# The last chunk's shared experts and choices placed among the last tiles: a gated cross-attention block with a mixture of experts

## The chip, the cores and the metric

The kernel runs on one core of one Trainium2 chip. The metric is the device time of one execution in microseconds (us). The profile names the core's engines PE (TensorE, matrix products; PEld is its weight load), DVE (VectorE), ACT (ScalarE), POOL (GpSimd) and SP (SyncE, which here only starts transfers). SPq, ACTq and POOLq are the transfers that these three engines start.

## The reference

```python
x = x + tanh(g_xattn) * xattn(layernorm(x), ctx, ctx, mask)      # 128 x 64 tokens of width 128, 16 heads
x = x + tanh(g_ffn) * ffn(layernorm(x))
# ffn, for each of the 8192 tokens xt:
scores = softmax(xt @ gate_w.T); top_vals, idx = top_k(scores, 2)     # 8 experts, 2 chosen
for each chosen expert e, xs = xt * its score:
    h  = silu(xs @ w1[e].T + b1[e])
    y += (h @ w2[e].T + b2[e]) * (xs @ w3[e].T + b3[e])
z = silu(xt @ sw1.T) * (xt @ sw2.T) @ sw3.T                           # shared experts, 256 wide
return y + z
```

All data is float32. The routed experts and the shared experts add to the same rows of the output.

## The kernel before

The 8192 tokens are 16 chunks (`NC`) of 512. A software pipeline of `STEPS` steps works on four chunks at once: in step `s`, chunk `c0 = s` gets its projections and first scores, `c1 = s - 1` its attention, `c2 = s - 2` the output projection, the second layernorm, the gate and the first product of the shared experts (`shared_first(c2, 0)`), and `c3 = s - 3` the rest of the shared experts (`shared_second`, `shared_first(c3, 1)`, `z`, `z_add`), the choice of two experts (`top_two`) and the scatter of its rows. The order of the operations in a step is written out by hand, for each engine.

Chunks 0 to 14 are routed. Their rows are scattered by POOL into bins in HBM (`scatter`, L572), one bin for each expert, in four groups of chunks: 0 to 3, 4 to 7, 8 to 11, and 12 to 14. Each group is then worked off in tiles of 256 rows of one expert, 88 tiles in all (`TILES`): 0 to 22, 23 to 45, 46 to 68, and 69 to 87. For a tile SP loads the rows (`rows_load`, `xr`, L416, a ring of 4) and the expert's weights (`weights_load`, `wt`, L427, a ring of 6); PE transposes the rows (`tile_x` L1449, or `tile_rows` L1459 after the loop), makes the first product (`tile_up` L1540, `tile_first` L1467) and the second ones (`tile_down` L1547 and L1549, `tile_second` L1486 and L1488); ACT copies (L777) and applies the silu (L783); DVE adds the biases (`x32`, L1148 or L1224); POOL (L599) or DVE (L1249) multiplies to `yr`; SP stores it (L436). When a group's last tiles are stored, POOL gathers each chunk's two result rows for each token (`gather`, L591, eight for a chunk, into `yg` or, for the chunks whose place `k` in the order is 9 to 12, into `pr`), and DVE adds them to the chunk (`combine`, L1137), which SP stores (L405).

The loop gives a step six slots (`SLOTS`) for tiles; the table `TILE_AT` says which tile starts in which slot. The tiles that the loop doesn't reach come after it. Their transposes and products have two banks each in turn (`bank_x`, `bank_x2`), since attention no longer needs them; the product `yr` is DVE's; and from tile `WEIGHTS_LOADED` on, `w2`, `w3` and their biases are read from tables that hold all eight experts (`w_all`, `b_all`, 1 MB each, in the place of `qexp`), so that ACT then loads only `w1` and `b1` (L792, 64.5 KB in place of 320.5 KB). A third table, `w_first` (516 KB, in the place of `kexp`), is for chunk 15.

Chunk 15 isn't routed: all eight experts work on all its rows, in ten units (`unit(u)`): transpose for expert `u` (L1499), first product for expert `u - 1` (L1509), second ones for expert `u - 2` (L1519, L1522), and `all_down` on DVE (L1230, L1234, L1237). `UNIT_AFTER` says behind which tile a unit stands. With `STEPS = 19` the constants are: the loop leaves off at tile `DOWN` = 70 (PE's second products), `SUMMED` = 69 (DVE), `WEIGHTS_LOADED` = 75; units 0 to 3 stand behind tiles 72, 76, 80 and 84, and units 4 to 9 behind tile 87. The combines after the loop are those of chunk 6 behind tile 70, 7 behind 74, 8 behind 78, 9 behind 82, 10 and 11 behind 86, 12 behind unit 7, 13 and 14 behind unit 9.

SP starts the three tables just ahead of its part of the last step:

```python
sp.wait_ge(p_s, at(NC, CB, 0))
sp.dma_start(w_first, w_up.rearrange("p (e n) -> p e n", e=E)).then_inc(s_table, 16)
sp.dma_start(w_all, w_rows.rearrange("p (k e) -> p k e", k=2)).then_inc(s_table, 16)
sp.dma_start(b_all, b_rows.rearrange("(k e) -> k e", k=2).partition_broadcast(P)).then_inc(s_table, 16)
step(STEPS - 1)
```

A semaphore orders the work between engines; within an engine, and in SP's list of transfers, all is in program order, so that what stands behind a waiting instruction waits too.

Of the kernel before, what the change touches and what calls it, by code (L numbers as in the profile page):

```python
# [17 lines left out]
E = 8  # L18
P = 128
CHUNK = 512  # L20
NC = B * S // CHUNK
CB = CHUNK // S
# [80 lines left out]
def at(chunk, per_chunk, k):  # L103

    return chunk * per_chunk + k
# [6 lines left out]

STEPS = NC + 3


def live(c):
# [15 lines left out]


UNITS = E + 2
UNIT_AFTER = [min(DOWN + 2 + 4 * u, TILES - 1) for u in range(UNITS)]


def units(t):  # L140

    return [u for u in range(UNITS) if UNIT_AFTER[u] == t]

# [11 lines left out]
def build(nc, x, ctxT, mask, g_x, g_f, wqT, wkT, wvT, woT, bq, bk, bv, bo, gateT, wcat, b_rows, w_rows, w_up, sw1T,  # L155
          sw2T, sw3T, consts, out):
    with ExitStack() as ctx:
# [3 lines left out]
        def sem(name):  # L161
            return ctx.enter_context(nc.semaphore(name))
# [125 lines left out]


        late = [c for k in sorted(COMBINE_AT) if k >= STEPS - 2 for c in COMBINE_AT[k]]  # L290
        early = [c for c in late if GROUP_OF[c] + 1 < len(GROUPS)]
        last_group = [c for c in late if GROUP_OF[c] + 1 == len(GROUPS)]

        def late_chunks(t):

            return [c for i, c in enumerate(early) if min(SUMMED + 1 + 4 * i, TILES - 2) == t]

        def late_by_unit(u):

            return [c for i, c in enumerate(last_group) if min(UNITS - 3 + 2 * i, UNITS - 1) == u]  # L300


        b_all = qexp[:, 0, :, :, :].rearrange("p b g s -> p (b g s)").rearrange("p (k e) -> p k e", k=2)
        w_all = qexp[:, 1, :, :, :].rearrange("p b g s -> p (b g s)").rearrange("p (k e) -> p k e", k=2)
        w_first = kexp[:, :, :, :].rearrange("p r g n -> p (r g n)")[:, 0:E * (P + 1)].rearrange("p (e n) -> p e n", e=E)
        s_table = sem("tables_of_all_experts_loaded")
        TABLES_LOADED = 3 * 16
        LAST_ROW = P + 1

        def all_xT(e):  # L310
# [67 lines left out]
        def _(sp):  # L378
# [50 lines left out]
            def tile_store(t):  # L429
# [4 lines left out]
                else:  # L434
                    sp.wait_ge(v_mul, t - SUMMED + 1)
                sp.dma_start(ybin[g][j * T:(j + 1) * T, :].rearrange("(a p) d -> p a d", p=P),  # L436
                             yr[:, t % 3, :, :]).then_inc(stored(t)[0], 16)

            def step(s):
                q = SLOTS * s  # L440
                if s == 0:
# [23 lines left out]
                    store(c)  # L465
                if live(s - 1):
                    load_residual(s - 1)
                if q + 2 in TILE_AT:
                    weights_load(TILE_AT[q + 2])
                if q - 5 in TILE_AT:  # L470
# [6 lines left out]
                    weights_load(TILE_AT[q + 3])  # L477
                if q + 1 in TILE_AT:
                    rows_load(TILE_AT[q + 1])
                if q + 2 in TILE_AT:  # L480
                    rows_load(TILE_AT[q + 2])
                if q + 3 in TILE_AT:
# [11 lines left out]
                sp.dma_start(dst, src).then_inc(s_back, 16)  # L494
            for s in range(STEPS - 1):
                step(s)
            sp.wait_ge(p_s, at(NC, CB, 0))
            sp.dma_start(w_first, w_up.rearrange("p (e n) -> p e n", e=E)).then_inc(s_table, 16)
            sp.dma_start(w_all, w_rows.rearrange("p (k e) -> p k e", k=2)).then_inc(s_table, 16)
            sp.dma_start(b_all, b_rows.rearrange("(k e) -> k e", k=2).partition_broadcast(P)).then_inc(s_table, 16)  # L500
            step(STEPS - 1)
            rows = ROWS_LOADED
            for t in range(STORED, TILES):
                while rows < min(t + 6, TILES):
                    rows_load(rows)
                    rows += 1
                tile_store(t)
                for c in late_chunks(t):
                    store(c)
            for u in range(UNITS):  # L510
                for c in late_by_unit(u):
                    if u == UNITS - 1 and c == last_group[-1]:
                        sp.wait_ge(v_dall, E)
                        sp.dma_start(out[NC - 1].rearrange("p (t d) -> p t d", t=CT),
                                     part[:, (NC - 1) % PARTS, :, :]).then_inc(s_st[NC - 1], 16)
                    store(c)
            for c in range(NC):
                sp.wait_ge(s_st[c], 16)
# [142 lines left out]
        def _(act):  # L661
# [264 lines left out]
            for t in range(SIGMOID, TILES):  # L926
                while turned < min(t + 2, TILES):
                    tile_x(turned)
                    turned += 1
                tile_h(t)  # L930
                while weights < min(t + 5, TILES):
                    weights_load(weights)
                    weights += 1
                if t == DOWN + 1:
                    all_rows(0)
                for u in units(t - 1):
                    unit(u)
# [5 lines left out]
        def _(dve):  # L943
# [313 lines left out]
            for t in range(SUMMED, TILES):  # L1257
                if t == WEIGHTS_LOADED:
                    dve.wait_ge(s_table, TABLES_LOADED)
                if t < WEIGHTS_LOADED:  # L1260
                    tile_x3_x2(t)
                else:
                    tile_last_x3_x2(t)
                tile_out(t)
                for c in late_chunks(t):
                    combine(c)
                for u in units(t):
                    unit(u)
                    if t == TILES - 1:
                        for c in late_by_unit(u):  # L1270
                            combine(c)
# [3 lines left out]
        def _(pe):  # L1275
# [226 lines left out]
            def all_up(e):  # L1502
                pe.wait_ge(a_dx, e + 1)
                if e:
                    pe.wait_ge(a_dh, e)
                else:
                    pe.wait_ge(s_table, TABLES_LOADED)
                    pe.wait_ge(v_norm, at(NC, 2, 0))
                pe.matmul(ps[:, PVB, :], w_first[:, e, 0:P], all_xT(e)[:, :], start=True, stop=True).then_inc(p_dup, 1)  # L1509

# [145 lines left out]
            for t in range(DOWN, TILES):  # L1656
# [6 lines left out]
                while up < min(t + 2, TILES):  # L1663
                    tile_first(up)
                    up += 1
                tile_second(t)
                for u in units(t):
                    unit(u)

# [56 lines left out]
```

## Time and profile before

| | |
|---|---|
| runs before, us | 721.06, 718.2, 721.08; median 721.06 |
| the profiled execution, us | 718.86, of which the span from the first to the last instruction is 717.0 |
| busy share of the span | PE 86%, PEld 69%, DVE 68%, ACT 64%, POOL 53% |
| mean granted clock of TensorE | 0.944 of full speed |
| transfers | 105.92 MB, mean 148 GB/s |
| the chain that ended last, by engine | PE 68%, issue 8%, DVE 8%, ACT 6%, POOL 5%, DMA 3% |

The shares are means over stages that differ. For a change at the end of the kernel, the stretches from 560 us on are what counts: there the page's slices show PE at 7, 8, 6, 5, 7, 9, 7, 5, 0 tenths, where most of those before stand at 9.

### The profile page before, as it was taken

The numbers are of one execution on the slowest core, as the hardware profiler recorded it, in microseconds if no ns is written. First come the engines' busy times: TensorE is split into PE (matmuls) and PEld (weight loads), VectorE is DVE, ScalarE is ACT, GpSimd is POOL, SyncE is SP. The second block draws the span as 40 slices with busy tenths as digits, with TensorE's granted clock in tenths as the row PEclk, the third lists the DMA queues.
The fourth block names the chain that finished last, engine by engine and source line by source line (L and its number), as shares of the span: only waits on it lengthen the run. The fifth ranks groups of instructions, "written<-read, shape, count | busy, mean of one in ns | idle before, by whom it ended". The sixth has DMA issues, their size and how long they took to land.

```text
span 717.0 us, 19435 instructions
## 1 busy us (share of the span) xinstructions
PE 617.0 (86%) x6856; PEld 498.2 (69%) x6856; DVE 486.2 (68%) x1361; ACT 460.3 (64%) x834; POOL 380.2 (53%) x431
## 2 busy tenths in 40 slices
PE   3589998998999999989999999899998786579750
PEld 1466676775878787878788888687877665567540
DVE  1555777868877676767776878878776642357871
ACT  5267788787877778767787777677846241265410
POOL 2001446355262727262577686757777561477473
PEclk9588999999999999999999999999999977899995
DMA  3737506324644545425446465275555466586222
GB/s 96 248 112 280 187 24 211 131 82 169 190 129 121 159 123 156 123 83 156 148 134 185 134 189 141 74 208 155 146 162 149 127 168 222 163 215 182 92 63 73
DMA packets 92063, 105.92 MB, mean 148 GB/s; under 512 B 10816, under 2 KB 60736, under 8 KB 91712
## 3 DMA queue, kind: packets, MB, share of 16 engines
q1 hardware_dynamic: 72208, 68.75, 32.0%
q10 hardware_dynamic: 12080, 20.19, 8.0%
q0 software_dynamic: 7680, 15.74, 7.7%
q8 instruction: 56, 0.92, 0.5%
q14 instruction: 39, 0.32, 0.2%
HBM read 62.18 MB, written 42.47 MB: 146 GB/s over the span
## 4 chain that ended last, share of the span: by engine, by line
PE 68%; issue 8%; DVE 8%; ACT 6%; POOL 5%; DMA 3%; ACTq 1%; SPq 0%; POOLq 0%; DVEq 0%
PE ps L1296 8%; PE ps L1282 7%; PE ps L1374 7%; PE ps L1321 4%; PE ps L1540 4%; PE ps L1547 4%; PE ps L1437 4%; PE ps L1419 4%; PE ps L1427 4%; PE ps L1549 4%; POOL yg L591 3%; PE ps L1353 3%; PE ps L1366 2%; PE ps L1449 2%; PE ps L1343 2%
## 5 line engine op out<-in xcount | busy, mean ns | idle before, releaser
L572 POOL DMA_INDIRECT xbin<-xs,idx x120 | 117.8, 981 | 44.0 <-issue 32.0
L1112 DVE TENSOR_REDUCE smax<-ps 128x8 f32<-128x512 f32 x128 | 87.3, 682 | 42.1 <-PE ps L1374 42.0
L591 POOL DMA_INDIRECT yg<-ybin,idy x88 | 86.8, 986 | 23.4 <-issue 21.2
L599 POOL TENSOR_TENSOR yr<-x 128x256 f32<-128x256 f32 x69 | 50.9, 740 | 89.0 <-DVE x L1148 84.1
L679 ACT ACTIVATE prT<-ps 128x512 f32<-128x512 f32 x128 | 76.0, 594 | 33.0 <-PE ps L1282 32.9
L1117 DVE TENSOR_TENSOR pr<-ps,smax 128x512 f32<-128x512 f32 x128 | 88.5, 691 | 4.4
L1282 PE MATMUL ps<-cst,pr 128*128 128x128 f32 x512 | 80.4, 280 | 2.6 <-ACT prT L679 2.6
L530 POOL TENSOR_TENSOR ve<-mv,eps_s 128x4 f32<-128x4 f32 x32 | 6.4, 198 | 142.3 <-DVE mv L975 142.2
L783 ACT ACTIVATE hb<-ps,wt 128x256 f32<-128x256 f32 x88 | 41.6, 472 | 55.6 <-PE ps L1540 47.8
L1282 PEld LDWEIGHTS ps<-cst,pr 128*128 128x128 f32 x512 | 58.9, 142 | 24.6 <-issue 17.7
L1374 PEld LDWEIGHTS ps<-kexp,qexp 64*128 64x128 f32 x1024 | 72.0, 199 | 1.9
L1374 PE MATMUL ps<-kexp,qexp 64*128 64x128 f32 x1024 | 71.6, 282 | 0.0
L777 ACT ACTIVATE xc<-ps 128x256 f32<-128x256 f32 x88 | 33.5, 382 | 59.0 <-PE ps L1449 49.7
L1148 DVE TENSOR_TENSOR x<-ps,wt 128x512 f32<-128x512 f32 x75 | 51.4, 685 | 29.0 <-PE ps L1549 20.7
L673 ACT ACTIVATE pr<-pr 128x1024 f32<-128x1024 f32 x64 | 67.4, 1054 | 5.3 <-DVE pr L1117 5.2
L1296 PEld LDWEIGHTS ps<-vexp,prT 128*64 128x64 f32 x2048 | 62.5, 138 | 8.3 <-issue 6.9
L1296 PE MATMUL ps<-vexp,prT 128*64 128x18 f32 x2048 | 65.4, 212 | 0.2 <-ACT prT L679 0.2
L1547 PE MATMUL ps<-wt,xc 128*128 128x128 f32 x280 | 46.8, 292 | 8.4 <-DVE x L1148 8.4
L1540 PE MATMUL ps<-xc,wt 128*128 128x256 f32 x142 | 48.7, 427 | 3.7 <-ACT hb L783 2.1
L702 ACT ACTIVATE qexp<-ps,bqm,cst 128x512 f32<-128x512 f32 x64 | 46.2, 780 | 6.3 <-PE ps L1337 6.3
L1547 PEld LDWEIGHTS ps<-wt,xc 128*128 128x128 f32 x280 | 40.5, 200 | 12.4 <-issue 8.3
L1549 PE MATMUL ps<-wt,hb 128*128 128x128 f32 x280 | 44.9, 285 | 0.0
(162 smaller groups left out, 1299.0 us busy)
## 6 DMA issues: line engine op xcount, KB each, us to landing
wt<-in_wcat SPq DMA_DIRECT2D x75, 320.5 KB, 3.1
xbin<-zero ACTq DMA_DIRECT2D x8, 2304.0 KB, 12.4
xr<-xbin SPq DMA_DIRECT2D x88, 128.0 KB, 2.9
ybin<-yr SPq DMA_DIRECT2D x88, 128.0 KB, 3.0
xin<-in_x SPq DMA_DIRECT2D x16, 256.0 KB, 3.5
cT<-in_ctxT SPq DMA_DIRECT2D x16, 256.0 KB
part<-in_x SPq DMA_DIRECT2D x16, 256.0 KB, 3.8
out<-part SPq DMA_DIRECT2D x16, 256.0 KB, 2.6
```

Source lines behind the costliest of these rows:

```text
L572: pool.indirect_dma_start(out=xbin[GROUP_OF[r] % 2], out_offset=bass.IndirectOffsetOnAxis(ap=idx[:, r, j // 2, i:i + 1], axis=0), in_=xs[: ...
L591: pool.indirect_dma_start(out=gathered(c)[:, j // 2, i, :], out_offset=None, in_=ybin[GROUP_OF[c]], in_offset=bass.IndirectOffsetOnAxis(ap ...
L673: act.activation(p2, p2, ACT.Exp).then_inc(a_exp, 1)
L679: act.activation(prT[:, b % 4, :, :].rearrange("p g q -> p (g q)"), ps[:, PTB, :], ACT.Copy).then_inc(a_pt, 1)
L1112: dve.reduce_max(smax[:, r, :], s4, AX.X).then_inc(v_max, 1)
L1117: dve.tensor_tensor(part_of, s4.rearrange("q (b a) k -> q b a k", b=2), bc(smax[:, r, :].rearrange("q (b a) -> q b a", b=2), 3, S), ALU.su ...
L1282: last = pe.transpose(ps[:, PTB, g * P:g * P + P], pr[:, b, g, :], ident)
L1296: last = pe.matmul(ps[S * j:S * j + S, PVB, col:col + w], prT[:, one, g, S * j:S * j + S], vexp[:, n % 2, BURST * i + one, g, w * j:w * j ...
L1374: last = pe.matmul(o[:, b % 2, :, pair, :], qexp[S * r:S * r + S, m % 2, b, 2 * pair:2 * pair + 2, :].rearrange("f m q -> f (m q)"), kexp[ ...
L1540: pe.matmul(ps[:, TA, T:2 * T], w1(t), xc[:, t % 4, :], start=True, stop=True).then_inc(p_g, 1)
L1547: pe.matmul(ps[:, TB, P * i:P * i + P], xc[:, t % 4, P * i:P * i + P], w3(t), start=True, stop=True)
L1549: last = pe.matmul(ps[:, TB, T + P * i:T + P * i + P], hb[:, t % 2, P * i:P * i + P], w2(t), start=True, stop=True)
```

## The change

The loop has one step less (`STEPS = 18`). What the last step did beside tiles, the rest of the shared experts for chunk 15 and its choice of experts, is put among the tiles after the loop, on PE, ACT and DVE. The six tiles whose stages stood in that step are worked like the others after the loop, with two banks in turn, their product `yr` on DVE, and six more tiles (69 to 74) with `w2`, `w3` and biases from the tables. The constants become `DOWN` = 64, `SUMMED` = 63, `WEIGHTS_LOADED` = 69. Units 0 to 3 now stand behind tiles 74, 78, 82 and 86, units 4 to 9 again behind tile 87. The combines after the loop: chunk 5 behind tile 64, 6 behind 68, 7 behind 72, 8 behind 76, 9 behind 80, 10 behind 84, 11 behind unit 5, 12 behind unit 7, 13 and 14 behind unit 9. `w_all` is loaded in the middle of what is now the last step, `b_all` later in it, between the rows of two tiles, and `w_first` after the store of tile 64, with a semaphore of its own.

```diff
-STEPS = NC + 3
+STEPS = NC + 2
...
-UNIT_AFTER = [min(DOWN + 2 + 4 * u, TILES - 1) for u in range(UNITS)]
+LATE_BEHIND, LATE_EVERY = 6, 4
+UNIT_AFTER = [min(DOWN + 10 + 4 * u, TILES - 1) for u in range(UNITS)]
...
+        tile_of_late = []
+        for c in late:
+            g = GROUP_OF[c]
+            ready = FIRST_TILE[g] + NT[g] - 1 + LATE_BEHIND
+            tile_of_late.append(max([ready, SUMMED + 1] + [t + LATE_EVERY for t in tile_of_late[-1:]]))
+        by_unit = [c for c, t in zip(late, tile_of_late) if t > TILES - 2]
...
-        TABLES_LOADED = 3 * 16
+        s_first = sem("up_weights_of_all_experts_loaded")
+        TABLES_LOADED = 2 * 16
...
+            def load_table(dst, src):
+                sp.wait_ge(p_s, at(NC, CB, 0))
+                sp.dma_start(dst, src).then_inc(s_table, 16)
...
                     load_residual(s - 1)
+                if s == STEPS - 1:
+                    load_table(w_all, w_rows.rearrange("p (k e) -> p k e", k=2))
                 if q + 2 in TILE_AT:
                     weights_load(TILE_AT[q + 2])
...
                     rows_load(TILE_AT[q + 1])
+                if s == STEPS - 1:
+                    load_table(b_all, b_rows.rearrange("(k e) -> k e", k=2).partition_broadcast(P))
                 if q + 2 in TILE_AT:
                     rows_load(TILE_AT[q + 2])
...
-            sp.wait_ge(p_s, at(NC, CB, 0))
-            sp.dma_start(w_first, w_up.rearrange("p (e n) -> p e n", e=E)).then_inc(s_table, 16)
-            sp.dma_start(w_all, w_rows.rearrange("p (k e) -> p k e", k=2)).then_inc(s_table, 16)
-            sp.dma_start(b_all, b_rows.rearrange("(k e) -> k e", k=2).partition_broadcast(P)).then_inc(s_table, 16)
             step(STEPS - 1)
...
                 tile_store(t)
+                if t == STORED + 1:
+                    sp.dma_start(w_first, w_up.rearrange("p (e n) -> p e n", e=E)).then_inc(s_first, 16)
...
 # ACT
-                if t == DOWN + 1:
+                if t == DOWN + 2:
+                    shared(NC - 1, 1)
+                if t == DOWN + 9:
                     all_rows(0)
...
 # DVE
                 tile_out(t)
+                if t == SUMMED:
+                    top_two(NC - 1)
+                if t == DOWN:
+                    shared(NC - 1, 0)
+                if t == DOWN + 2:
+                    shared(NC - 1, 1)
+                    weights_of_all(NC - 1)
+                if t == DOWN + 3:
+                    z_add(NC - 1)
...
 # PE
-                    pe.wait_ge(s_table, TABLES_LOADED)
+                    pe.wait_ge(s_first, 16)
...
                 tile_second(t)
+                if t == DOWN:
+                    shared_second(NC - 1, 0)
+                if t == DOWN + 1:
+                    shared_first(NC - 1, 1)
+                if t == DOWN + 2:
+                    shared_second(NC - 1, 1)
+                if t == DOWN + 3:
+                    z(NC - 1)
                 for u in units(t):
                     unit(u)
```

## Rows read from the trace of the kernel before

**Rows 1.** Windows of two stretches: length, busy time, granted clock, DMA share, GB/s.

```profile
590.00:622.40 32.40, 20.63 (x96) 16.16 (x96) 8.79 (x17) 5.83 (x14) 7.72 (x9) 0.79 0.58 193
622.40:674.20 51.80, 43.04 (x296) 35.70 (x294) 36.04 (x65) 28.67 (x70) 35.95 (x37) 1.00 0.68 185
```

**Rows 2.** DMA view, 560 to 640 us: the tables, median us to landing.

```profile
qexp<-in_w_rows SPq DMA_DIRECT2D x1, 1024.0 KB, 7.9
qexp<-in_b_rows SPq DMA_DIRECT2D x1, 1024.0 KB, 11.1
```

**Rows 3.** Timeline of SP: start, us, queue and line, what is started.

```profile
569.03 0.36 SPq L405 DMA_DIRECT2D out<-part  x1
574.24 0.34 SPq L427 DMA_DIRECT2D wt<-in_wcat  x1
...
588.66 0.43 SPq L500 DMA_DIRECT2D qexp<-in_b_rows  x1
589.84 0.40 SPq L416 DMA_DIRECT2D xr<-xbin  x1
```

**Rows 4.** Timeline of PE, transposes of a tile's rows in the loop.

```profile
579.18 0.69 PE L1449 MATMUL ps<-cst,xr 128*128 128x128 f32 x2 [2.33 <-DMA xr<-xbin]
...
590.04 0.38 PE L1449 MATMUL ps<-cst,xr 128*128 128x128 f32 x2
...
600.08 0.69 PE L1449 MATMUL ps<-cst,xr 128*128 128x128 f32 x2 [3.78 <-DMA xr<-xbin]
...
617.32 0.69 PE L1449 MATMUL ps<-cst,xr 128*128 128x128 f32 x2 [3.97 <-DMA xr<-xbin]
```

**Rows 5.** Waits of SP, 590 to 622.4 us: total, times, longest.

```profile
SPq L427 <- DVE x L1148: 14.2, 4, 8.4
```

**Rows 6.** Groups by line, 590 to 622.4 us: busy us, mean ns, idle before.

```profile
L1437 PE MATMUL ps<-sw_s,sh 128*128 128x128 f32 x16 | 2.9, 361 | 0.0
...
L1427 PE MATMUL ps<-x2T,sw_s 128*128 128x512 f32 x4 | 2.2, 626 | 0.0
```

**Rows 7.** Timeline of PE after the loop.

```profile
623.87 0.61 PE L1486 MATMUL ps<-wt,xc 128*128 128x128 f32 x4
...
659.65 0.60 PE L1499 MATMUL ps<-cst,xs 128*128 128x128 f32 x4
...
662.74 0.38 PE L1459 MATMUL ps<-cst,xr 128*128 128x128 f32 x2
...
667.90 0.71 PE L1486 MATMUL ps<-qexp,xc 128*128 x4 [1.19 <-DVE x L1224]
```

**Rows 8.** Timeline of DVE.

```profile
588.35 0.18 DVE L1028 TENSOR_REDUCE lsum<-lexp 128x4 f32<-128x32 f32 x1
...
590.29 0.69 DVE L1148 TENSOR_TENSOR x<-ps,wt 128x512 f32<-128x512 f32 x1 [0.19 <-DVE topi L1038]
...
662.94 1.29 DVE L1230 TENSOR_TENSOR xin<-ps,qexp 128x512 f32<-128x512 f32 x2 [0.39 <-PE ps L1522]
...
666.96 0.69 DVE L1224 TENSOR_TENSOR x<-ps,qexp 128x512 f32<-128x512 f32 x1 [0.83 <-PE ps L1488]
...
669.56 3.13 DVE L1137 SCALAR_TENSOR_TENSOR part<-pr,tgf,part 128x512 f32<-128x512 f32 x4
673.03 0.69 DVE L1224 TENSOR_TENSOR x<-ps,qexp 128x512 f32<-128x512 f32 x1 [0.34 <-issue]
673.75 0.42 DVE L1249 TENSOR_TENSOR yr<-x 128x256 f32<-128x256 f32 x1
```

**Rows 9.** The gathers' line: duration ns least, median and most, from 574 us on.

```profile
L591 POOL DMA_INDIRECT yg<-ybin,idy x40: 940/945/1401, 575.0 to 706.7; - x40
```

**Rows 10.** Timeline of POOL, gathers before and after the wait for the last tile.

```profile
587.35 1.13 POOL L591 DMA_INDIRECT yg<-ybin,idy  x1
...
676.28 1.02 POOL L591 DMA_INDIRECT pr<-ybin,idy  x1 [6.68 <-DMA ybin<-yr]
...
706.65 0.94 POOL L591 DMA_INDIRECT yg<-ybin,idy  x1 [0.30 <-issue]
```

More of the change, by code:

```diff
@@ L290, in build @@
         late = [c for k in sorted(COMBINE_AT) if k >= STEPS - 2 for c in COMBINE_AT[k]]
-        early = [c for c in late if GROUP_OF[c] + 1 < len(GROUPS)]
-        last_group = [c for c in late if GROUP_OF[c] + 1 == len(GROUPS)]
+        tile_of_late = []
[4 more added lines that the diff above has]
+        by_unit = [c for c, t in zip(late, tile_of_late) if t > TILES - 2]
         def late_chunks(t):
-            return [c for i, c in enumerate(early) if min(SUMMED + 1 + 4 * i, TILES - 2) == t]
+            return [c for c, at_tile in zip(late, tile_of_late) if at_tile == t and t <= TILES - 2]
         def late_by_unit(u):
-            return [c for i, c in enumerate(last_group) if min(UNITS - 3 + 2 * i, UNITS - 1) == u]
+            return [c for i, c in enumerate(by_unit) if min(max(UNITS - 3 + 2 * (i - len(by_unit) + 3), 1), UNITS - 1) == u]
         b_all = qexp[:, 0, :, :, :].rearrange("p b g s -> p (b g s)").rearrange("p (k e) -> p k e", k=2)
@@ L510, in _ @@
             for u in range(UNITS):
+                if u == UNITS - 1:
+                    sp.wait_ge(v_dall, E)
+                    sp.dma_start(out[NC - 1].rearrange("p (t d) -> p t d", t=CT),
+                                 part[:, (NC - 1) % PARTS, :, :]).then_inc(s_st[NC - 1], 16)
                 for c in late_by_unit(u):
[L512 to L515, printed above, removed]
                     store(c)
```

## The prediction

> **What bounds the kernel now.** The page came first: its slices show PE near full until about 560 us and poor from there, so the end was read by stretches. The loop's last step runs from 590.04 us, when PE turns the first tile of the step [rows 4], to about 622.4 us; the tiles behind the loop run to the last product `yr` (673.75 + 0.42 = 674.2 us) [rows 8]; then come the last gathers. In the last step no engine is busy for two thirds of its 32.4 us: PE 20.6 (part of it at the low level of its clock, mean 0.79), DVE 8.8, ACT 5.8, POOL 7.7 [rows 1]. So this stretch is bound by waits. The view of PE's waits and SP's own tell which. The three tables are started just ahead of the step (the last at 588.66); the rows of tile 68, started 1.2 us behind them at 589.84, reach PE at 600.08, after 3.78 us of idle PE [rows 3, 4]: the tables take 7.9 and 11.1 us to land [rows 2], and the rows stand behind them in SP's list. Then SP itself stands for 14.2 us in `weights_load`, which needs a buffer that DVE frees with an older tile [rows 5], with the loads of rows behind it: PE turns the rows of tile 70 only at 617.32, again after 3.97 us of waiting for them [rows 4]. The reader is to see a ring of waits (weights, rows, products, weights), with one bank for each kind of product, and without attention to fill the gaps.
>
> The tiles behind the loop go better: second products of tile 70 at 623.87 and of tile 87 at 667.90 [rows 7], 17 tiles with four units in 44.0 us, PE busy for 43.0 of 51.8, clock 1.00 [rows 1]. The end is a fixed chain: POOL waits 6.68 us for the store of tile 87, starts 24 gathers from 676.28 to 706.65, one in (706.65 - 676.28)/23 = 1.32 us [rows 10]; the last combine and store end the span at 717.0. That is 717.0 - 674.2 = 42.8 us from the product of tile 87 to the end. Whatever brings that product forward brings the end forward, as long as POOL is free by then.
>
> **The change part by part.** The loop before the last step is as it was, so both kernels stand at 590.04 with tile 63 done on PE.
>
> *Six tiles.* What is left to do up to tile 70 is six tiles' worth. Their pace behind the loop: 44.0 us over 17 tiles, of which four units are part. A full unit takes PE 662.74 - 659.65 = 3.09 us [rows 7]; units 0 and 1 are one and two thirds of a unit's parts, so I count 2.6 units, 8.0 us, and (44.0 - 8.0)/17 = 2.12 us for a tile. Counting all four as full gives 1.86, none 2.59: these are the bounds. I take 2.12: six tiles 12.7 us (11.2 to 15.5). The turn from the loop to the tail (two transposes, a copy, a first product ahead of the second products of tile 64) I put at 1.6 us, an estimate from instructions of 0.4 to 0.7 us each [rows 4, 8].
>
> *Shared experts and choices.* PE: three products (two `shared_second`, one `shared_first`), where the four instructions of two of them took 2.2 us, and `z`, 2.9 us at the low clock [rows 6]. That is 3.3 + 2.9 = 6.2 us at most, and 4.4 with `z` at about half of it and some overlap (4 to 6). They were in the old step too, so only their place is new. DVE: `top_two` is 588.35 to 590.29, 1.9 us [rows 8]; all else that DVE did in the old step is 8.8 us with six `x32` of 0.69 [rows 1, 8], so 4.7 us of shared, weights, `z_add` and one combine. With that, six tiles' products `yr` (0.42 each, formerly POOL's) and one more combine (3.13/2 = 1.6 [rows 8]), DVE has 4.1 + 2.5 + 4.7 + 1.6 + 1.9 = 14.8 us against PE's 17: it doesn't bound, but each small piece stands between `x32` of one tile and the next, and PE waits for some: 1.5 us (0 to 5). ACT does two silus as before, inside its 5.8 us of work [rows 1]: hidden. Together tile 70 stands at 590.0 + 1.6 + 12.7 + 4.4 + 1.5 = 610.2 where it stood at 623.9: 13.7 us earlier (17.1 with the lower bounds, 5.8 with the upper ones).
>
> *Tiles 69 to 74 from the tables.* PE and DVE read a row number first. The trace shows 0.34 us of such an issue gap on DVE [rows 8]; I charge 0.3 us for each of the five that lie behind tile 70: 1.5 us lost (0 to 3). The weights from HBM for six tiles shrink from 320.5 to 64.5 KB, 1.5 MB less in a stretch whose DMA share is 0.68 [rows 1]: nothing I can bank, since no wait there names the weights.
>
> *Before the last tile.* Today DVE makes two combines of 3.13 us ahead of `x32` of tile 87 (673.03), though PE began its products at 667.90 [rows 7, 8]. They now stand elsewhere, but unit 3 comes to stand right ahead of tile 87: PE 3.09 us, then `all_down` on DVE, 662.94 to 666.96 [rows 8], 4.0 us with the gap. From the start of PE's products of tile 87 to its `yr`: now 674.2 - 667.9 = 6.3 us, then some 0.2 + 4.0 + 0.7 + 0.4 = 5.3: 1.0 us gained.
>
> *The tables.* `w_all` goes out behind the store at 569.03; the next transfer is held until 574.24 by a wait on DVE [rows 3], so 1 MB has 5 us of an idle list. Its 7.9 us to landing was taken in a crowd of three [rows 2]; if it lasted as long alone, 2.9 us of it would lie on the rows of tile 64, for which PE already waits 2.33 us at 579.18 [rows 4]. I take 0 (0 to 3). `b_all` goes out at some 582 us ahead of the rows of tiles 66 and 67, needed 8 us later: cover 8 us against 11.1 in the crowd, 0 taken (0 to 3). `w_first` is needed by unit 1, 14 tiles on: hidden.
>
> *POOL's gathers.* POOL no longer stands behind six products. From 587.35 [rows 10] it has 6 gathers of chunk 6, 8 of chunk 7 and 32 of chunks 8 to 11. At 0.945 us plus the issue, at most 1.32 each [rows 9, 10], these are 46 x 1.32 = 60.7 us; chunk 7 waits for the combine of chunk 5 (behind tile 64), chunk 8 for that of chunk 6 and the store of tile 68 (both some 608), so 608 + 32 x 1.32 = 650. The last product is expected at 674.2 - 13.2 = 661: 11 us of cover. If tiles came much faster, this would be the next bound.
>
> *A port.* The six products moved to DVE read two SBUF tensors while POOL gathers. The gathers' line shows 945 ns in the median and 1401 at most [rows 9], with the products of 19 tiles already on DVE. The Trainium skill, page "SBUF — State Buffer", section "Who interferes with whom", says that a DVE instruction with two SBUF inputs locks out a GpSimd instruction that reads SBUF. By that rule each moved product could hold a gather for its 0.42 us, 2.5 us in all, within the 11 us of cover; by the row nothing. The sum is the same by both.
>
> Sum: -13.7 + 1.5 - 1.0 = -13.2 us. The span goes from 717.0 to 703.8, and with the 1.86 us that lie around it (718.86 - 717.0) to 705.7. The profiled execution is 2.2 us under the median of the runs (721.06), 0.7 over the lowest.
>
> **The rivals.**
>
> 1. *As summed*, 705.7; by itself 702 to 710. Chance 0.66.
>
> 2. *PE works at its own pace* from 590 on: waits nothing, tiles at 1.86, no loss at the tables: -17.1 - 1.0 = -18.1, 700.8; with some of the tail's waits gone too, 697 to 702. For it: the two banks, rows loaded five tiles ahead. Against: in the tail PE is idle for 8.8 of 51.8 us today [rows 1]. Chance 0.13.
>
> 3. *The small pieces add up instead of overlapping*: each of PE, ACT and DVE waits for the next at the shared products, and tiles go at 2.59: -5.8 + 1.5 - 1.0 = -5.3, 713.6; 710 to 715. For it: shared_first and shared_second use one bank and pass PE, ACT and DVE by turns. Chance 0.14.
>
> 4. *Nothing gained*: gathers run later than I count, at the longest 1.40 + 0.3 = 1.7 us each, so that POOL is ready at 608 + 54 = 662 and then takes 24 x 1.7 for the last ones, 9.1 us more than now at 1.32; -13.2 + 1 + 9.1 = -3.1, 715.8; 715 to 718. Against: the median is 945 ns beside the same DVE work [rows 9]. Chance 0.03.
>
> 5. *Slower: the tables lie on the path of chunk 15.* `w_all` ahead of the rows of tile 64 and `b_all` ahead of those of 66 and 67, behind which everything in the last step stands in PE's order. Each wholly exposed costs its landing, 7.9 + 11.1 = 19.0 us [rows 2]: 705.7 + 19.0 = 724.7. It decides from 13.2 us of exposure on. For it: the rows of tile 68 did just that [rows 3, 4], and those of tile 64 have no slack. Against: the 5 us and 8 us of cover. The Trainium skill, page "DMA: Bandwidth & Descriptors", section "Queues, rings and completion order", says that descriptors of one row's ring are consumed in ring order, so rows started behind a table wait for it. By this rule the delay is what is left of the table when the rows start, 3 us at each place; the trace's 10 us for tile 68 agree in kind. Chance 0.04.
>
> **How the numbers follow.** Predicted 705.7. The range takes in case 1 and the greater part of 2 and 3: 698 to 713 leaves out the lower edge of 2 (0.03), the upper part of 3 (0.06), and 4 and 5 (0.07), under 2 in 10. 0.5% is 3.6 us, about what a measurement of this kernel can tell from no change: faster (below 717.5) 0.93, same 0.03, slower 0.04.
>
> **What would show it.** In the new trace: tile 64's second products at 591 to 593 and tile 70's near 610; no PE wait of over 2 us for `xr` behind 590; the granted clock 1.00 from 590 on, where it fell to a mean of 0.79; `yr` of tile 87 near 661; POOL done with chunk 11 before 652 and idle until the last store; 24 gathers and 42.8 us to the end, as now. Wrong would make it: `xr` waits at 576 to 596 longer than 2.33 us (the tables), DVE's `combine` waiting for a gather ahead of a tile, tiles above 2.6 us, or a clock that falls again.

## The result, and the profile after

| | before | changed |
|---|---|---|
| runs, us | 721.06, 718.2, 721.08, 717.84 | 702.93, 702.64, 700.9, 701.93 |
| median, us | 719.63 | 702.28 |
| ratio, 95% interval | | 0.9758, 0.9724 to 0.9791 |
| profiled execution: us, span | 718.86, 717.0 | 702.93, 701.1 |
| mean granted clock | 0.944 | 0.972 |
| transfers, MB | 105.92 | 104.36 |

The change makes the kernel 17.3 us faster by the medians. The prediction was 705.7 with a range of 698 to 713; it is 3.4 us too slow. The gain itself was forecast as 13.2 us, 4.1 too small: the sum started from the profiled execution, which is a little under the median before. The profiled executions differ by 15.9 us of span, and that is what the traces can explain.

In the changed kernel's trace the windows view (columns as in [rows 1]) shows the stretch behind the loop. Until 610 us PE is busy for 18.6 of 20 us, where it was busy for 20.6 of 32.4 in the old last step:

```profile
590.00:610.00 20.00, 18.64 (x122) 15.26 (x120) 14.81 (x42) 7.97 (x20) 13.71 (x14) 0.98 0.75 216
610.00:622.40 12.40, 10.11 (x60) 8.76 (x60) 7.03 (x12) 6.55 (x18) 9.48 (x10) 0.86 0.75 199
```

The timeline of PE gives the landmarks: the rows of tile 64, the second products of tiles 63 (still in the loop), 64, 65 (with a shared product between) and 70, the one wait that is left, and tile 87:

```profile
581.63 0.44 PE L1472 MATMUL ps<-cst,xr 128*128 128x128 f32 x2 [2.66 <-DMA xr<-xbin]
...
590.46 0.74 PE L1570 MATMUL ps<-wt,xc 128*128 128x128 f32 x4
...
592.93 0.61 PE L1509 MATMUL ps<-wt,xc 128*128 128x128 f32 x4
...
593.82 1.02 PE L1450 MATMUL ps<-x2T,sw_s 128*128 128x512 f32 x2
...
595.34 0.61 PE L1509 MATMUL ps<-wt,xc 128*128 128x128 f32 x4
...
607.85 0.61 PE L1509 MATMUL ps<-qexp,xc 128*128 x4
...
613.15 0.44 PE L1482 MATMUL ps<-cst,xr 128*128 128x128 f32 x2 [1.97 <-DMA xr<-xbin]
...
615.79 0.64 PE L1482 MATMUL ps<-cst,xr 128*128 128x128 f32 x2
...
652.64 0.61 PE L1509 MATMUL ps<-qexp,xc 128*128 x4
```

DVE has `all_down` of unit 3 right ahead of tile 87, and the product of that tile ends at 658.3:

```profile
655.19 1.14 DVE L1251 SCALAR_TENSOR_TENSOR part<-xin,w_out,part 128x128 f32<-128x128 f32 x4
657.16 0.69 DVE L1238 TENSOR_TENSOR x<-ps,qexp 128x512 f32<-128x512 f32 x1 [0.83 <-DVE part L1251]
657.89 0.42 DVE L1263 TENSOR_TENSOR yr<-x 128x256 f32<-128x256 f32 x1
```

POOL is done with the gathers of chunk 11 at 651.5, waits for tile 87 and then gathers as before:

```profile
650.57 0.95 POOL L603 DMA_INDIRECT pr<-ybin,idy  x1 [0.30 <-issue]
660.40 1.05 POOL L603 DMA_INDIRECT pr<-ybin,idy  x1 [8.87 <-DMA ybin<-yr]
...
690.71 0.95 POOL L603 DMA_INDIRECT yg<-ybin,idy  x1 [0.30 <-issue]
```

The two 1 MB tables, in the DMA view of 560 to 640 us, land sooner than in the burst of [rows 2]:

```profile
qexp<-in_w_rows SPq DMA_DIRECT2D x1, 1024.0 KB, 6.5
qexp<-in_b_rows SPq DMA_DIRECT2D x1, 1024.0 KB, 5.3
```

For a ledger I cut the end of every trace at three landmarks: A from the second products of tile 63 to those of tile 70, B from there to those of tile 87, C from there to the end of that tile's `yr`, D from there to the end of the span.

| us | tile 63 at | A | B | C | D | span |
|---|---|---|---|---|---|---|
| before | 589.0 | 34.9 | 44.0 | 6.3 | 42.8 | 717.0 |
| changed | 590.5 | 17.4 | 44.8 | 5.7 | 42.8 | 701.1 |

The difference of 15.9 us is A (-17.5), B (+0.8), C (-0.6) and a start that is 1.5 us later. This last is not shown to be an effect of the change: over the twelve runs below, some with 19 steps and some with 18, tile 63 stands anywhere from 587.3 to 590.1 us.

### The profile page after: what moved, and what is told of

It reads as the page before. It is cut to its first block, busy times and chain, and to the rows that moved or that the text cites. A ratio compares the mean times of both kernels' runs of the same rounds, so it can differ in the third digit from the quotient of the medians.

```text
span 701.1 us, 19489 instructions
## 1 busy us (share of the span) xinstructions
PE 611.6 (87%) x6856; PEld 493.4 (70%) x6856; DVE 488.6 (70%) x1367; ACT 460.6 (66%) x834; POOL 377.4 (54%) x425
## 2 busy tenths in 40 slices
DMA packets 92064, 104.36 MB, mean 149 GB/s; under 512 B 10816, under 2 KB 61504, under 8 KB 91712
## 4 chain that ended last, share of the span: by engine, by line
PE 71%; DVE 10%; issue 5%; ACT 5%; POOL 4%; DMA 4%; ACTq 1%; SPq 1%; DVEq 0%; POOLq 0%
PE ps L1319 8%; PE ps L1305 7%; PE ps L1397 7%; PE ps L1344 5%; PE ps L1563 4%; PE ps L1570 4%; PE ps L1442 4%; PE ps L1460 4%; PE ps L1450 4%; PE ps L1572 4%; PE ps L1389 3%; PE ps L1376 3%; PE ps L1366 2%; PE ps L1472 2%; PE ps L1417 2%
## 5 line engine op out<-in xcount | busy, mean ns | idle before, releaser
L611 POOL TENSOR_TENSOR yr<-x 128x256 f32<-128x256 f32 x63 | 46.1, 734 | 66.9 <-DVE x L1162 62.6
L795 ACT ACTIVATE hb<-ps,wt 128x256 f32<-128x256 f32 x88 | 41.6, 473 | 46.2 <-PE ps L1563 40.3
L1162 DVE TENSOR_TENSOR x<-ps,wt 128x512 f32<-128x512 f32 x69 | 47.3, 685 | 11.0 <-PE ps L1572 6.5
L1570 PE MATMUL ps<-wt,xc 128*128 128x128 f32 x256 | 41.4, 285 | 6.2 <-DVE x L1162 6.2
L1563 PE MATMUL ps<-xc,wt 128*128 128x256 f32 x130 | 43.4, 416 | 1.9 <-issue 1.0
L603 POOL DMA_INDIRECT pr<-ybin,idy x32 | 32.7, 1021 | 18.3 <-issue 9.5
L1570 PEld LDWEIGHTS ps<-wt,xc 128*128 128x128 f32 x256 | 35.5, 192 | 9.5 <-issue 6.7
```

The costliest lines, as they stand in the source:

```text
L603: pool.indirect_dma_start(out=gathered(c)[:, j // 2, i, :], out_offset=None, in_=ybin[GROUP_OF[c]], in_offset=bass.IndirectOffsetOnAxis(ap ...
L1162: dve.tensor_tensor(x32[:, t % 2, :, :, :], ps[:, bank_x2(t), :].rearrange("p (k a d) -> p k a d", k=2, a=TP), b32(t), ALU.add).then_inc(v ...
L1563: pe.matmul(ps[:, TA, T:2 * T], w1(t), xc[:, t % 4, :], start=True, stop=True).then_inc(p_g, 1)
L1570: pe.matmul(ps[:, TB, P * i:P * i + P], xc[:, t % 4, P * i:P * i + P], w3(t), start=True, stop=True)
```

## The experiments

Times are medians, with the ratio to the kernel before that was run on the same chip and its 95% interval. What a kernel changes is given against the kernel before (19 steps) or the changed one (18 steps).

### The tables alone

```diff
 # the kernel before: SP, step 17
+                if s == STEPS - 2:
+                    load_table(w_all, ...)      # behind load_residual
+                if s == STEPS - 2:
+                    load_table(b_all, ...)      # behind rows_load(TILE_AT[q + 1])
 # SP, behind the loop
+                if t == STORED + 1:
+                    sp.dma_start(w_first, ...).then_inc(s_first, 16)
-            (the three loads ahead of the last step)
```

> The kernel before (19 steps) with only the three tables moved: the 1 MB table of w2 and w3 in the middle of step 17, the biases' table between the rows of two tiles in step 17, the 516 KB table after the store of tile 70. Theory (the ring of waits in the last step, not the tables, costs the time): the wait of PE for the rows of tile 68 (3.78 us) and its low clock behind it go, but SP still waits in weights_load ahead of rows; 3 to 6 us faster than before, 714 to 717 us. Rival (the tables' burst is the whole cause): 13 to 17 us faster. Rival (the tables delay the rows in step 17 as much as they did in step 18): no change or slower.

Measured: 711.46 us, 0.9894 (0.9846 to 0.9942), against a median of 718.1. A fell from 34.9 to 27.4. In the timeline of PE the wait for the rows of tile 68 is gone and the one for tile 70 is still there, with the low clock behind it (0.69 us for the two transposes of a tile, which take 0.38 elsewhere):

```profile
588.77 0.66 PE L1554 MATMUL ps<-wt,xc 128*128 128x128 f32 x4
...
609.42 0.69 PE L1456 MATMUL ps<-cst,xr 128*128 128x128 f32 x2 [4.16 <-DMA xr<-xbin]
...
616.18 0.61 PE L1493 MATMUL ps<-wt,xc 128*128 128x128 f32 x4
```

So the tables' place is worth more than I expected (7.5 us in A, 3 to 6 forecast), and not the 13 of the rival. B is 44.5, 0.4 above before.

### The burst in the changed kernel

```diff
 # the changed kernel: SP
-                (the loads of w_all and b_all in the step, of w_first behind tile 64)
             step(STEPS - 1)
+            sp.dma_start(w_first, ...).then_inc(s_first, 16)
+            load_table(w_all, ...)
+            load_table(b_all, ...)
```

> The changed kernel (18 steps) with the three tables started in one burst behind SP's last step, where the kernel before had them. Theory (shortening the loop is the gain, the tables' places a small one): the rows of tile 68 to 70 come late once, 4 to 8 us slower than the changed kernel, 706 to 710 us, still 10 us faster than before. Rival (the tables' places are the gain): back to 715 us or more. Rival (they are hidden anyway): within 1 us of the changed kernel.

Measured: 708.09 us, 0.9844 (0.9788 to 0.9901). A is 25.3 in place of 17.4: 7.9 us, about what the tables alone gave, from the other side. That is the theory's 4 to 8 us. PE waits for the first rows that are started behind the burst:

```profile
590.06 1.01 PE L1567 MATMUL ps<-wt,xc 128*128 128x128 f32 x4
...
602.74 0.69 PE L1479 MATMUL ps<-cst,xr 128*128 128x128 f32 x2 [5.30 <-DMA xr<-xbin]
...
615.37 0.61 PE L1506 MATMUL ps<-qexp,xc 128*128 x4
```

### SP's order alone

```diff
 # the kernel before: SP's last step, each load of rows ahead of a load of weights,
 # and the stores of tiles one by one between them
+                rows_load(TILE_AT[q - 2]); weights_load(TILE_AT[q - 1]); tile_store(TILE_AT[q - 7])
+                rows_load(TILE_AT[q - 1]); weights_load(TILE_AT[q]); tile_store(TILE_AT[q - 6])
...
+                rows_load(TILE_AT[q + 3]); weights_load(TILE_AT[q + 4]); tile_store(TILE_AT[q - 2])
```

> The kernel before with only the order of SP's list in its last step changed: each load of rows ahead of the load of weights that waits for DVE, tables in one burst as before. Theory (SP's order is half of the ring): PE no longer waits 3.97 us for the rows of tile 70, 4 to 7 us faster than before, 713 to 716 us; the wait for the rows of tile 68 behind the tables stays. Rival (one bank for each product sets the pace of the step whatever SP does): under 2 us faster.

Measured: 713.59 us, 0.9929 (0.9898 to 0.996). A is 30.4, 4.5 us less than before. The wait behind the tables stays, that for tile 70 is gone:

```profile
587.52 0.61 PE L1570 MATMUL ps<-wt,xc 128*128 128x128 f32 x4
...
599.10 0.69 PE L1472 MATMUL ps<-cst,xr 128*128 128x128 f32 x2 [4.32 <-DMA xr<-xbin]
...
617.88 0.61 PE L1509 MATMUL ps<-wt,xc 128*128 128x128 f32 x4
...
621.16 0.44 PE L1482 MATMUL ps<-cst,xr 128*128 128x128 f32 x2 [2.22 <-DMA xr<-xbin]
```

The last line is a new wait, for the rows of tile 73 behind the loop. B is 46.4, 2.3 us more than before, so that of the 4.5 us only 2.2 are left at tile 87. In this trace tile 63 also stands 1.5 us earlier than before, which isn't the edit's, so the 4.5 us between the medians are too high as a price of the order.

### One bank for the second products

```diff
 # the changed kernel
-    return SC1 if t >= DOWN and (t - DOWN) % 2 == 0 else TB
+    return SC1 if t >= DOWN + 6 and (t - DOWN) % 2 == 0 else TB
...
+                if t < DOWN + 6:
+                    pe.wait_ge(v_x32, t)
+                else:
+                    pe.wait_ge(v_x32, t - 1)
```

> The changed kernel with only one bank for the second products of tiles 64 to 69: each tile's products on PE wait until DVE has read those of the tile before. Theory (two banks make the pace of 1.6 us a tile): DVE reads a tile in 0.7 us and does small pieces between, so PE waits 0.7 to 1.5 us for each of six tiles, 4 to 8 us slower than the changed kernel, 706 to 710 us. Rival (DVE is done in time anyway, the second bank is worth nothing): within 1.5 us of it.

Measured: 701.5 us, 0.9756 (0.9709 to 0.9804): no slower. A is 17.7 against 17.4. The one wait on DVE that PE has for it (the changed kernel has none there) is 0.29 us:

```profile
597.37 0.68 PE L1511 MATMUL ps<-wt,xc 128*128 128x128 f32 x4 [0.29 <-DVE x L1162]
```

My theory fell here. In the changed order the second bank of these products is worth nothing: between two tiles' second products stand a transpose, a first product and, here, a shared product, and DVE has read the bank by then. The second bank of the transposes and first products (`bank_x`) was not tried.

### Both mends in the old last step

```diff
 # the kernel before, with the edits of "the tables alone" and of "SP's order alone"
```

> The kernel before (19 steps) with both edits of earlier runs: tables in three places (alone 7.6 us at its own runs) and rows ahead of weights in SP's last step (alone 5.1). Theory (the last step is slow by its waits for rows and the low clock that follows them, not by being a step of the loop): the two add up, 11 to 14 us faster than before, 704 to 707 us, most of what the change gives. Rival (the step's single banks and POOL's products hold it): no more than 9 us faster, 709 us or more.

Measured: 709.65 us, 0.9896 (0.9806 to 0.9986). In A the two add up: 23.3, 11.6 us less than before, where they gave 7.5 and 4.5 alone. In the time they don't: it is 7.8 us by the medians, where 11 to 14 were expected and the rival said no more than 9. 2.4 us are given back in B (46.4), where PE waits 3.06 us for the rows of tile 74. The run with SP's order alone gives back as much, and the run with the tables alone only 0.4, so most of this comes with SP's new order and not with the place of `w_first`, which is started at 615.86, behind these rows. They are started at 613.25 and take some 5 us to arrive, while the share of the DMA engines is 0.94 to 1.11 from 613 to 619 us. SP's start and three lines of PE:

```profile
613.25 0.38 SPq L417 DMA_DIRECT2D xr<-xbin  x1
```

```profile
588.84 0.88 PE L1577 MATMUL ps<-wt,xc 128*128 128x128 f32 x4
...
612.10 0.61 PE L1516 MATMUL ps<-wt,xc 128*128 128x128 f32 x4
...
618.49 0.44 PE L1489 MATMUL ps<-cst,xr 128*128 128x128 f32 x2 [3.06 <-DMA xr<-xbin]
```

A is still 5.9 us above the changed kernel's. In this step PE waits for DVE ahead of `tile_down` (columns: total, times, longest):

```profile
PE ps L1577 <- DVE x L1178: 2.8, 3, 1.3
```

Here some tiles' second products stand close behind each other with one bank, in an order made to be filled with attention.

### The 19 steps mended further

```diff
 # as the last one, and
-                while rows < min(t + 6, TILES):
+                while rows < min(t + 7, TILES):
-                if t == STORED + 1:
+                if t == STORED + 3:
```

> The kernel before (19 steps) with tables in three places, rows ahead of weights in SP's last step, and behind the loop rows one tile earlier and the 516 KB table two tiles later. Theory (the waits for rows explain 11.7 us of the step and the 3.6 us given back behind it; the order of the step itself costs 5.7 us): 705 to 707 us, which stays 5 us or so above the changed kernel with rows one tile earlier (699.8). Rival (the loop's step costs nothing once rows are in time): 702 us or less.

Measured: 707.42 us, 0.984 (0.9812 to 0.9869), 0.4 above the range of the theory and far from the rival's 702. B is 44.7, so most of what was given back is regained (0.7 above before); A is 22.4, with the products of tile 63 at 589.25 and of tile 70 at 611.65:

```profile
589.25 0.61 PE L1577 MATMUL ps<-wt,xc 128*128 128x128 f32 x4
...
611.65 0.61 PE L1516 MATMUL ps<-wt,xc 128*128 128x128 f32 x4
```

That is 5 us more than with 18 steps, and this trace says what they are. In this stretch PE waits for no rows and the granted clock is 1.00, but PE is idle for 5.1 of the 22.4 us; in the changed kernel it is idle for 0.9 of 17.4. Besides the same 2.8 us for DVE as in the last run, PE waits for ACT, which has to empty the one bank of a tile's first product before the next:

```profile
PE ps L1570 <- ACT hb L813: 1.3, 2, 0.7
```

So 4.1 of the 5 us are idle time of PE, most of it in such waits inside the old step.

### Units where they stood before

```diff
 # the changed kernel
-UNIT_AFTER = [min(DOWN + 10 + 4 * u, TILES - 1) for u in range(UNITS)]
+UNIT_AFTER = [min(DOWN + 8 + 4 * u, TILES - 1) for u in range(UNITS)]
-                if t == DOWN + 9:
+                if t == DOWN + 7:
                     all_rows(0)
```

> The changed kernel with units 0 to 3 behind tiles 72, 76, 80 and 84, as before the change, in place of 74, 78, 82 and 86. Theory (a unit right ahead of tile 87 costs DVE's all_down, 4 us, minus what PE needs anyway): the product of tile 87 comes 0.5 to 2 us earlier against its second products on PE, total 0 to 2 us faster than the changed kernel, hardly to be told in the times, to be read in the trace. Rival (units one tile behind a combine hold DVE longer, and the move cost nothing): 0 to 1 us slower.

Measured: 702.67 us, 0.978 (0.9706 to 0.9854): not to be told from the changed kernel in the times. In the trace C is 3.3 in place of 5.7, and B 45.5 in place of 44.8. So a unit right ahead of tile 87 costs 2.4 us there. B is 0.7 more, which is less than the 1.3 us by which B differs between two traces of the changed kernel (see its second run below).

### Rows one tile earlier

```diff
 # the changed kernel: SP behind the loop
-                while rows < min(t + 6, TILES):
+                while rows < min(t + 7, TILES):
```

> The changed kernel with the rows of a tile started one tile earlier behind the loop (six tiles ahead of the store in place of five). Theory (what is left of the ring: the rows of tile 74 stand behind the store of chunk 6, PE waits 1.97 us for them and then runs 5 us at the low clock, which costs 2.5 us more): this wait goes, 3 to 5 us faster than the changed kernel, 697.5 to 699.5 us. Rival (the wait moves to another tile or to ACT): under 1.5 us.

Measured: 699.79 us, 0.9733 (0.9662 to 0.9804). B is 41.8 in place of 44.8, and PE has no wait for rows behind 590 us. That is 3.0 us in the trace, 1.7 against the second trace of the changed kernel (B 43.5), and 2.5 in the medians of two sets of runs: at or under the lower end of the 3 to 5 us that were expected.

### Units late

```diff
 # the changed kernel
-UNIT_AFTER = [min(DOWN + 10 + 4 * u, TILES - 1) for u in range(UNITS)]
+UNIT_AFTER = [min(DOWN + 16 + 4 * u, TILES - 1) for u in range(UNITS)]
```

> The changed kernel with units 0 and 1 behind tiles 80 and 84 and all others behind tile 87, so that no all_down stands ahead of the last tile. Theory (the end is the product of tile 87 plus a fixed 42.8 us of POOL's gathers, during which DVE and PE have 8 to 10 us to spare): tile 87 5 to 7 us earlier, 695 to 698 us. Rival (the gathers of chunk 11 end at 651.5 us, and POOL is the bound): not more than 8.9 us can be gained. Rival (DVE's units now end behind the gathers): no faster than the changed kernel.

Measured: 694.87 us, 0.9655 (0.9583 to 0.9727). That is 7.4 us by the medians of two sets of runs, of which the trace shows 3.7 in B and C and 3.2 in an earlier start, which isn't the edit's; so 7.4 is too high. C is 2.7, but B 44.1, hardly less than with four units in it: without them PE runs into the rows (total, times, longest, of the waits in 590 to 650 us).

```profile
PE ps L1482 <- DMA xr<-xbin: 7.9, 4, 3.0
```

### Units late and rows early

```diff
 # the edits of the last two together
```

> The changed kernel with both edits of earlier runs: units 0 and 1 behind tiles 80 and 84 and the others behind tile 87 (alone 694.9 us), rows started one tile earlier (alone 699.8). In the trace of the first PE still waits some 8 us for rows between tiles 70 and 87, as the units no longer fill those gaps. Theory: these waits go, and POOL, which was idle for 5.5 us ahead of the last tile's gathers, becomes the bound: 689 to 691.5 us. Rival (the chain of eight units behind tile 87 on PE, ACT and DVE is the bound by now): it moves with tile 87, also some 690; then DVE's last two combines stand back to back. Rival (the waits are bandwidth, not order): 694 us or more.

Measured: 691.83 us, 0.9627 (0.9594 to 0.966), the fastest of all. B is 37.0, and PE waits 0.4 us for rows. POOL has nothing left to spare. In the other runs the first gather for the last group starts 2.1 us behind the last product `yr`; here the product ends at 646.04, but POOL is busy with chunk 11 until 648.61 and starts it at 648.92, 0.8 us late. With a few longer gathers behind it, D grew from 42.6 to 44.1.

```profile
PE ps L1482 <- DMA xr<-xbin: 0.4, 1, 0.4
```

```profile
648.92 0.95 POOL L603 DMA_INDIRECT pr<-ybin,idy  x1 [0.30 <-issue]
```

### One unit fewer behind the last tile

```diff
 # the changed kernel, with rows one tile earlier and
+UNIT_AFTER = [min(DOWN + 12 + 4 * u, TILES - 1) for u in range(UNITS)]
```

> The changed kernel with rows started one tile earlier and units 0, 1 and 2 behind tiles 76, 80 and 84, all others behind tile 87, so that one all_down stands ahead of the last tile. Theory (the last tile sets the end until POOL does): between the two, 692 to 696 us. Rival (the units behind tile 87 set the end of the kernel with two late ones): faster than that one, 689 us or less.

Measured: 694.46 us, 0.9653 (0.9622 to 0.9684). B 40.3, C 3.3, D 42.5: the last tile sets the end, as expected, and POOL waits 3.08 us for it.

```profile
652.16 0.95 POOL L603 DMA_INDIRECT pr<-ybin,idy  x1 [3.08 <-DMA ybin<-yr]
```

### The changed kernel again

> The changed kernel once more, on the chip of the three runs beside it, as their yardstick: 701 to 703 us. A chip that gives something else moves the other three by as much.

Measured: 701.62 us, 0.9753 (0.9707 to 0.98), A 17.3, B 43.5, C 5.7, D 42.6. Beside it on the same chip the fastest version is 9.8 us faster by the medians. By the traces it is 8.8 us, of which 1.5 are an earlier start; 7.2 are B, C and D.

B is 1.3 us less than in the first trace of the same kernel. PE waited twice for rows here too, but shorter, and the granted clock stayed at 1.00:

```profile
611.59 0.44 PE L1482 MATMUL ps<-cst,xr 128*128 128x128 f32 x2 [1.22 <-DMA xr<-xbin]
...
631.25 0.44 PE L1482 MATMUL ps<-cst,xr 128*128 128x128 f32 x2 [1.73 <-DMA xr<-xbin]
```

So a difference of about 1 us in B between two single traces is not an effect.

## Why the prediction was right, and where it was off

*What bounds the kernel, and that the old last step is bound by waits:* right. Both causes that were named are shown. In A the tables' burst is worth 7.5 us in 19 steps and 7.9 in 18; rows behind SP's wait in `weights_load` are worth 4.5, of which the new order gives 2.3 back in B. I had read them as 3.78 and 3.97 us of waiting [rows 4]. The wait is not the whole price: behind the first of them the granted clock was 0.50 from 600 to 608 us, and the stalled tile holds DVE and SP in turn.

*Six tiles:* mis-sized. Tile 64 stood at 592.93, 2.47 us behind tile 63; I had 1.6 us from PE's next transpose, itself 1.0 behind tile 63, which makes 2.6. From there to tile 70 it took 14.9 us where 12.7 + 4.4 + 1.5 = 18.6 were summed, and this is nearly the whole miss: 3.7 us. In the profiled span the miss looks smaller, 2.7 us (701.1 against 703.8), because the start that is 1.5 us later, for which the sum has no term, hides part of it. The shared products took the time from 593.82 to 594.68, 596.39 to 597.47, 599.01 to 599.87 and 601.42 to 603.48 in the timeline of PE, 4.9 us with their gaps; 4.4 + 1.5 had been charged. The rest, 14.9 - 4.9 = 10.0 us for six tiles, is 1.67 a tile, not 2.12, and below what I had called a lower bound, 1.86. Tiles 65 to 68, which still have their weights loaded, take 1.60 each, and tiles 69 and 70, from the tables, 1.84 each. Tile 65 stands 2.41 us behind tile 64 with a shared product of 0.86 between them: 1.55 us, in which PE waits for nothing that the profile shows. The 2.12 came from the old tail, and I had put only PE's own 3.09 us on a unit. The waits of PE in the kernel before between 623 and 668 us (as above: total, times, longest) show what else was in it:

```profile
PE ps L1459 <- ACT hb L783: 4.7, 4, 1.7
```

One such wait comes with each unit: ACT scales the unit's rows ahead of the next tile's `xc` and `hb`. Without these 4.7 us the pace is (44.0 - 8.0 - 4.7)/17 = 1.84 us. The run with units late and rows early has the same pace, with all tiles from the tables, where neither a unit nor ACT's scalings stand: from tile 70 (605.48) to tile 80 (624.93) it is 19.45 us, 2.95 of them from tile 73 to 74, where PE waits for ACT, and the other nine tiles take 1.83 each. In its timeline of PE and ACT:

```profile
611.11 0.71 PE L1509 MATMUL ps<-qexp,xc 128*128 x4 [0.17 <-issue]
...
612.99 0.41 PE L1482 MATMUL ps<-cst,xr 128*128 128x128 f32 x2 [0.72 <-ACT hb L795]
...
614.06 0.71 PE L1509 MATMUL ps<-qexp,xc 128*128 x4 [0.23 <-issue]
```

```profile
610.57 1.26 ACT L813 ACTIVATE xs<-xn,zero,w_in 128x128 f32<-128x128 f32 x3 [0.67 <-issue]
```

So 2.12 is 1.60 of a tile, 0.24 of a tile from the tables (1.84 - 1.60) and 0.28 (4.7/17) of waits for ACT that come with units. Of these the first applies to tiles 65 to 70, the second to two of them, the third to none. The measured 1.67 is faster even than the 1.86 of rival 2, where PE goes at its own pace: in A that rival's picture held, and the summed one did not. That the whole still came out just inside the 702 to 710 of case 1 is in part luck: the second set of runs of the same kernel gave 701.62. The combines, which I suspected on seeing the 1.67, cost nothing as long as their gathers are there. In the same run the combine of chunk 8 at 620.01 us stands between tiles 78 and 79, which are 1.66 us apart. That of chunk 9 had to wait for its gather, and then PE waited for `x`:

```profile
631.05 1.54 DVE L1151 SCALAR_TENSOR_TENSOR part<-pr,tgf,part 128x512 f32<-128x512 f32 x2 [3.23 <-DMA pr<-ybin,idy]
```

```profile
633.58 0.71 PE L1509 MATMUL ps<-qexp,xc 128*128 x4 [1.48 <-DVE x L1238]
```

DVE's extra pieces between tiles 64 and 70, for which I charged 1.5 us and rival 3 up to 5, cost next to nothing: PE waited 0.32 us for DVE, at tile 69.

*The two banks*, named in rival 2 as speaking for it: for the second products they are worth nothing in the new order, as the run with one bank shows; for the first products this was not tried. *POOL no longer making products:* argued only, not tried by itself. What the loop's step costs beside the two mended waits is 5 to 6 us (A 22.4 and 23.3 against 17.4). In the run with 22.4 PE is idle 4.1 us longer than in the changed kernel, mostly ahead of a bank that DVE or ACT has still to read. That the old order and its single banks cause this only together is the likeliest reading, but no run keeps the order and adds the banks.

*Tiles 69 to 74 from the tables:* 1.5 us charged, for five tiles behind tile 70; there are only four, 71 to 74, as tile 75 was read from the tables before. B rose by 0.8 in one trace, with 1.97 us of waiting for rows and 3 to 4 us of low clock in it that had nothing to do with the tables, and fell by 0.5 in the other. By the paces above a tile from the tables costs 0.24 us more, 1.0 us for the four, so 1.5 was somewhat too much.

*Before the last tile:* 5.3 us forecast, 5.7 measured, and the run with the old places of the units confirms the term: without a unit there it is 3.3.

*The tables:* nothing charged, and the wait for the rows of tile 64 went from 2.33 [rows 4] to 2.66 us. In the run with the burst, where no table stands ahead of these rows, it was 2.53. With SP's order alone, where none stands ahead of them either, it was 2.62. So no cost of `w_all` can be told from the spread, and rival 5 is out: the tables land in 6.5 and 5.3 us in the changed kernel, not 7.9 and 11.1. The Trainium skill, page "DMA: Bandwidth & Descriptors", section "Queues, rings and completion order", says that on each engine descriptors are consumed in ring order. The burst in 18 steps agrees: PE waited 5.30 us for the first rows started behind it.

*POOL's gathers:* 650 us forecast for the end of chunk 11, 651.5 measured, idle for 8.87 us before the last tile. The median gather took 952 ns where it took 945 before [rows 9], but a median can't show six products. One by one, of the gathers that start beside a moved product, those at 595.33 and 602.75 us took 0.95 us and those at 598.61 and 600.03 took 1.11 and 1.16: 0.2 us at most, not the 0.42 allowed for under "a port", and with 8.87 us to spare no part of the time. That the products caused even this is not shown.

*What would show it:* the landmarks came as listed, a little sooner. One held only by its letter: no wait for rows behind 590 us was to exceed 2 us, and it was 1.97, but followed by low clock. One did not hold: the clock was to be 1.00 from 590 us on, and it was 0.98 to 610 and 0.86 to 622.4. The first is the end of a low stretch that began ahead of 590 us (0.50 from 584 on). The cause of the second is what SP does for tile 74: its rows stand behind the store of chunk 6, which waits for a combine on DVE. That is the same ring as in the old step, once more, and the run with rows early breaks it.

## What to carry to other kernels

When a step of a hand-ordered pipeline has lost what filled it, look in its transfer queue for a load that the next tile needs behind a wait that the last tile must end; moving the load ahead of the wait can be worth more than the wait that the trace shows (7.5 us for one of 3.78 here, 4.5 for one of 3.97), but look at the next stretch too, which can give part of it back (2.3 of the 4.5). A pace taken from a mixed stretch holds the waits that the other work in it brings, not only that work's own time: take those waits out (here 4.7 us in 17 tiles) before the pace is used elsewhere. And ask at the end which engine has the fixed chain: here 24 gathers of 1.3 us after the last tile leave room for work that stands ahead of that tile, and moving it behind, with the rows in time, gave 9.8 us by the medians and 7.2 by the traces.

## What the runs showed of the hardware

Behind a wait of 1.97 us for rows the granted clock fell in the changed kernel: it was 0.50, the lower of its two levels (1.2 GHz), from 615 to 618 us, and the two transposes of a tile at 615.79 us took 0.64 us, where those of other tiles took 0.38. In the old step the same followed waits of 3.78 and 3.97 us. But the length of the wait alone does not decide it: with both mends in the old step the wait of 3.06 us ahead of 618.49 was followed by a granted clock of 1.00 throughout, and so were those of 1.22 and 1.73 us in the second run of the changed kernel. The same 1 MB table that took 11.1 us to land as third of three in a burst took 5.3 when it was started between two loads of rows. With units late and rows not early, PE got as much waiting as it had lost work: two units of 3.09 us went, and its waits for rows rose from 2.0 to 7.9 us.
